# State space layer: decays scanned from PSUM, rows expanded from fp32 by 32-row matmuls

**Profiler page.** The page is one execution under the profiler, slowest core; times in us unless marked ns, Lnnn a source line. Parts: engine busy times, 40 slices in busy tenths (PEclk is TensorE's granted clock), DMA queues, the critical chain, the costliest instruction groups (busy, mean ns, idle before and its releaser), DMA issues. The chain is left out here.

```text
span 436.8 us, 3925 instructions; the slowest of 8 cores (428.5 to 436.8 us)
## 1 busy us (share of the span) xinstructions
PE 283.1 (65%) x1188; PEld 141.2 (32%) x1188; DVE 270.4 (62%) x553; ACT 154.2 (35%) x310; POOL 189.4 (43%) x152
## 2 busy tenths in 40 slices
PE   0991170794576856888869993965455655365993
PEld 0670040341221212323247882421010100044882
DVE  2557031466487794693534499379999999847200
ACT  1174042250333532648724222595222222002220
POOL 2602222089999999920024320007455544521340
PEclk9996595695686996999999997795555555565999
DMA  6997856765700193030000000052310000000000
GB/s 167 319 206 101 197 147 161 168 130 140 154 5 1 24 210 140 14 100 2 0 1 2 0 2 0 1 145 72 72 26 0 0 0 1 0 0 2 13 12 29
DMA packets 17229, 30.11 MB, mean 69 GB/s; under 512 B 2668, under 2 KB 13052, under 8 KB 16692
## 3 DMA queue, kind: packets, MB, share of 16 engines
q1 hardware_dynamic: 16116, 26.50, 25.8%
q10 hardware_dynamic: 1088, 3.33, 2.4%
HBM read 23.35 MB, written 6.53 MB: 68 GB/s over the span
## 5 line engine op out<-in xcount | busy, mean ns | idle before, releaser
L1223 DVE CUSTOM_DVE_ANT_0 pair<-pair,bias_q 128x640 f32<-128x640 f32 x64 | 52.6, 833 | 41.1 <-PE pair L229 40.7
L229 PE MATMUL pair<-arena 114*128 114x512 bf16 (+1 forms) x128 | 33.3, 356 | 34.5 <-DMA arena<-qk_dram 23.2
L229 PE MATMUL pair<-arena,sel_rep 96*128 96x512 bf16 x64 | 32.3, 610 | 35.2 <-DVE late L1602 32.2
L1322 ACT ACTIVATE arena<-pair 128x512 f32<-128x512 f32 x60 | 34.7, 597 | 40.5 <-DVE pair L1241 32.7
L211 POOL TENSOR_TENSOR arena<-arena 128x256 f32<-128x256 f32 x32 | 20.9, 653 | 42.6 <-ACT arena L204 42.4
L1241 DVE TENSOR_TENSOR pair<-pair,bias_k 128x256 f32<-128x256 f32 (+2 forms) x60 | 28.2, 473 | 16.8 <-PE pair L1167 16.7
L1390 POOL TENSOR_TENSOR late<-late,arena 128x512 f32<-128x512 f32 x20 | 25.7, 1284 | 26.5 <-DVE late L1616 26.5
L1167 PE MATMUL pair<-arena 114*128 114x512 bf16 (+3 forms) x80 | 29.3, 376 | 11.6 <-DVE small L1223 7.8
L229 PEld LDWEIGHTS pair<-arena 114*128 114x128 bf16 x128 | 9.9, 107 | 59.8 <-issue 27.8
L1523 ACT ACTIVATE wqkv<-pair,a_rep 128x512 f32<-128x512 f32 x22 | 15.1, 687 | 37.3 <-DVE late L1616 21.0
L229 PEld LDWEIGHTS pair<-arena,sel_rep 96*128 96x128 bf16 x64 | 6.0, 106 | 67.1 <-DVE late L1602 56.2
(11 more groups left out here) (164 smaller groups left out, 671.0 us busy)
## 6 DMA issues: line engine op xcount, KB each, us to landing
bias_q<-skew_q SPq DMA_DIRECT2D x16, 192.0 KB, 5.2
bias_k<-skew_k SPq DMA_DIRECT2D x16, 144.0 KB, 5.4
arena<-in_x SPq DMA_DIRECT2D x4, 512.0 KB, 14.3
qk_dram<-arena SPq DMA_DIRECT2D x4, 480.0 KB, 7.2
arena<-qk_dram SPq DMA_DIRECT2D x8, 240.0 KB
dd_dram<-arena SPq DMA_DIRECT2D x4, 384.0 KB, 2.9
arena<-dd_dram SPq DMA_DIRECT2D x12, 128.0 KB, 3.0
arena<-qk_dram SPq DMA_DIRECT2D x8, 160.0 KB
```

The source lines that it names most:

```text
L229: last = pe.matmul(out[:, a:min(a + 512, n)], lhsT, rhs[:, a:min(a + 512, n)], start=start, stop=stop)
L1223: dve.tensor_tensor_reduce(out=slot(e)[:, 0:L], in0=slot(e)[:, 0:L], in1=bias_q[:, w0:w0 + L], scale=1.0, scalar=LOWEST, op0=ALU.add, op1= ...
L1322: act.activation(probs[n % NP][:, 0:tokens], slot(e)[:, 0:tokens], ACT.Exp).then_inc(exp_done, 1)
```

**Starting point.**

| what | value |
|---|---|
| time, median of 3 runs | 437.62 us (436.8 to 439.0) |
| the profiled execution, its span (slowest core, core 6) | 436.8 us |
| spans of the even cores 0, 2, 4, 6 | 435.9, 429.1, 436.3, 436.8 us |
| spans of the odd cores 1, 3, 5, 7 | 428.7, 428.5, 432.5, 429.6 us |
| core 6, busy in 300 to 385 us: PE, DVE, ACT, POOL | 44.20, 82.11, 21.56, 41.08 of 85 us |
| granted TensorE clock, 274.5 to 278.0 us and 300 to 385 us | 0.51 and 0.52 |

**Task.**

```python
x, z = split(x_in @ W_in)                      # x_in: (B, L, 256), normalised h
proj = x @ W_x                                 # 256 + 16 + 16 columns
delta = softplus(proj[..., :256] @ W_dt + b_dt)
B_ssm, C_ssm = proj[..., 256:272], proj[..., 272:]
A = -exp(A_log)                                # (256, 16)
h_t[d, n] = exp(delta[t, d] * A[d, n]) * h_{t-1}[d, n] + delta[t, d] * x[t, d] * B_ssm[t, n]
y_t[d]    = sum_n h_t[d, n] * C_ssm[t, n] + x[t, d] * D_param[d]
out = layernorm((y * silu(z)) @ W_out + x_in)
```

**Change tried.** All of PSUM is one tensor of eight 512-column slots: four for decays, three for inputs, one for the sums. Selection matmuls take 32 rows of fp32 delta or delta*x straight from SBUF (contraction 32, row group r), with an fp32 selection matrix that GpSimd widens from bf16 in the attention stage. The split into bf16 parts and both trips through DRAM go. ScalarE writes exp(delta*A) back into its PSUM slot, and the scan reads its decay there. A third of the B multiplies of an even core goes to GpSimd, with a copy out of PSUM by ScalarE ahead of it. An odd core scans the first 512 tokens of each group into one of two buffers, offset so that each group's last state stays, and then the last 128 tokens, four groups to a slot. Work of the second chunk and of silu(z) is placed between units of the scan loop. State buffers lie in the spent attention bias.

```diff
-        pair = [ctx.enter_context(nc.psum_tensor(f"pair{i}", [P, 1024], F32)) for i in range(4)]
+        psum = ctx.enter_context(nc.psum_tensor("psum", [P, 4096], F32))
+        pair = [psum[:, i * 1024:(i + 1) * 1024] for i in range(4)]
...
-        sel_rep = sb("sel_rep", [3 * 32, 4, P], BF16)
+        sel_bits = sb("sel_bits", [P, 4, P], BF16)
+        sel_rep = sb("sel_rep", [P, 4, P])
...
+            pool.wait_ge(prep["late_in"], 16 * (len(prep["small_loads"]) - 1))
+            pool.tensor_copy(prep["sel_rep"][:, :, :], prep["sel_bits"][:, :, :]).then_inc(padded, 1)
...
+    SLOT = 512
+    N_DECAY, N_INPUT = 4, 3
+    sums = psum[:, 7 * SLOT:7 * SLOT + n_out]
+    def decay(u):
+        return psum[:, u % N_DECAY * SLOT:(u % N_DECAY + 1) * SLOT]
+    def input_full(u):
+        at = N_DECAY + u % N_INPUT
+        return psum[:, at * SLOT:(at + 1) * SLOT]
...
+    pack = SLOT // n_out
+    assert first_out in (0, SLOT) and pack in (1, SUB)
+    units = [[n] for n in range(groups)] if first_out else []
+    units += [[c * per_chunk + (i * pack + m) % SUB * NR + (i * pack + m) // SUB for m in range(pack)]
+              if pack > 1 else [c * per_chunk + i] for c in range(KC) for i in range(per_chunk // pack)]
+    n_carried = groups if first_out else 0
...
+    by_pool = [u for u in range(len(units))
+               if (u % 3 == 1 if not first_out else u % 8 != 7 if u < n_carried else u % 2 == 0)]
+    by_dve = [u for u in range(len(units)) if u not in by_pool]
...
+    def carry(n):
+        a = groups // 2 - 1 - n // 2
+        return carries[n % 2][:, a:a + SLOT]
...
-    d_a = [*bufs(w["spent_qkv"], 2), *bufs(w["spent_win"], 1)]
-    N_A = len(d_a)
-    hs = [y_ft[:, 0, :], y_ft[:, 1, :], *squares[1]]
-    NH = len(hs)
...
+    NH, N_BX, N_DX = 8, 3, 4
+    spent = w["spent_bias"]
+    bufs = [spent[:, i * SLOT:(i + 1) * SLOT] for i in range(NH + N_BX + N_DX)]
+    hs, d_bx, d_xb = bufs[:NH], bufs[NH:NH + N_BX], bufs[NH + N_BX:]
...
+            def expand(u, src, to):
+                for n, at in members(u):
+                    c, s, r = split(n)
+                    rows = slice(32 * r, 32 * r + 32)
+                    last = pe.matmul(to[:, at], w["sel_rep"][rows, s, :], src[rows, c, tokens_of(u)],
+                                     start=True, stop=True)
+                return last
+            def expand_decay(u):
+                if u >= N_DECAY:
+                    pe.wait_ge(scan_done, scans_through(u - N_DECAY))
+                elif first_out and u < 2:
+                    pe.wait_ge(taken_dve, 1)
+                elif first_out:
+                    pe.wait_ge(taken_act, taken("x1"))
+                elif u < 2:
+                    pe.wait_ge(taken_dve, u + 1)
+                else:
+                    pe.wait_ge(taken_act, taken(("c", "x1")[u - 2]))
+                if members(u)[0][0] % per_chunk == 0:
+                    pe.wait_ge(d_full, 2 * (members(u)[0][0] // per_chunk) + 1)
+                expand(u, delta, decay(u)).then_inc(decay_ready, 1)
+            def expand_input(u):
+                before = u - N_INPUT
+                if before in by_pool:
+                    pe.wait_ge(input_kept, by_pool.index(before) + 1)
+                elif before in by_dve:
+                    pe.wait_ge(dve_input, by_dve.index(before) + 1)
+                elif u == 0 or first_out and u == 1:
+                    pe.wait_ge(taken_act, taken("b"))
+                elif first_out or u == 1:
+                    pe.wait_ge(taken_dve, 3)
+                if members(u)[0][0] % per_chunk == 0:
+                    pe.wait_ge(d_full, 2 * (members(u)[0][0] // per_chunk) + 2)
+                expand(u, dx, input_full(u)).then_inc(input_ready, 1)
...
+            for kind in ("u0", "x0", "b", "u1"):
+                project(kind)
+            for u in range(len(units)):
+                expand_decay(u)
+                if u == 0:
+                    expand_input(0)
+                if u < last_unit:
+                    expand_input(u + 1)
+                if u in during:
+                    project(during[u])
+                done = u + 1 - n_carried
+                if done % batch_units == 0 and done >= 2 * batch_units:
+                    sum_states(done // batch_units - 2)
...
+            def decays(u):
+                act.wait_ge(decay_ready, u + 1)
+                for n, at in members(u):
+                    c, s, r = split(n)
+                    gd = c * per_chunk + r * SUB + s
+                    act.activation(decay(u)[:, at], decay(u)[:, at], ACT.Exp, scale=w["a_rep"][:, gd:gd + 1])\
+                       .then_inc(decayed, 1)
+            def keep_input(u):
+                if u in by_pool:
+                    i = by_pool.index(u)
+                    act.wait_ge(input_ready, u + 1)
+                    if i >= N_DX:
+                        act.wait_ge(scan_done, scans_through(by_pool[i - N_DX]))
+                    act.activation(scan_input(u), input_full(u), ACT.Copy).then_inc(input_kept, 1)
             take_abs(0)
             take_exp(0)
-            take_squares(0)
-            take_u(0)
-            take("x", 0, xs[:, 0, cols])
+            take_squares(0, range(n_sq))
+            take("b")
             take_abs(1)
-            high_part(0, 0)
             take_exp(1)
...
+            take_squares(1, range(2))
+            for u in range(len(units)):
+                decays(u)
+                if u == 0:
+                    keep_input(0)
+                keep_input(u + 1)
+                if u == 0:
+                    take_squares(1, range(2, n_sq))
+                if u in during:
+                    take(during[u])
+                if u in (7, 8):
...
-            def first_rest(q):
-                dve.wait_ge(high_done, q + 1)
-                dve.tensor_tensor(rest_of(0, q), source(0, q), dpart[:, q, 0, cols], ALU.subtract)\
...
+            def input_of(u):
+                if u in by_dve:
+                    i = by_dve.index(u)
+                    dve.wait_ge(taken_act, taken("b"))
+                    dve.wait_ge(input_ready, u + 1)
+                    if i >= N_BX:
+                        dve.wait_ge(scan_done, scans_through(by_dve[i - N_BX]))
+                    times_b(dve, u, input_full(u)).then_inc(dve_input, 1)
+            def scans(u):
+                if u in by_pool:
+                    dve.wait_ge(pool_input, by_pool.index(u) + 1)
+                else:
+                    dve.wait_ge(dve_input, by_dve.index(u) + 1)
+                kept = u - n_carried
+                if kept >= NH:
+                    dve.wait_ge(y_done, (kept - NH) // batch_units + 1)
+                dve.wait_ge(decayed, scans_through(u))
+                for n, at in members(u):
+                    if u < n_carried:
+                        if n >= 2:
+                            dve.wait_ge(scan_done, n - 1)
+                        to, start = carry(n), 0.0
+                    else:
+                        to, start = states_of(u, at), carry(n)[:, SLOT - 1:SLOT] if n_carried else 0.0
+                        if n_carried:
+                            dve.wait_ge(scan_done, n_carried)
+                    dve.tensor_tensor_scan(to, decay(u)[:, at], scan_input(u)[:, at], start, ALU.mult, ALU.add)\
+                       .then_inc(scan_done, 1)
+            take("u0")
+            take("x0")
+            softplus(0, 1)
             delta_x(0)
...
+            take("u1")
             input_of(0)
...
+            for u in range(len(units)):
+                input_of(u + 1)
+                scans(u)
+                if u == 0:
+                    softplus(1, 3)
+                elif u == 3:
+                    delta_x(1)
+                elif u in (5, 6):
+                    one_more(u - 5)
+                elif u in (10, 11):
+                    silu_z(u - 10)
+                if u == n_carried + (groups // pack) // 2 + batch_units:
...
+                    pool.wait_ge(input_kept, by_pool.index(u) + 1)
+                    times_b(pool, u, scan_input(u)).then_inc(pool_input, 1)
+            AHEAD = 2
+            pool.wait_ge(taken_act, taken("b"))
+            for u in range(AHEAD):
+                input_of(u)
+            for u in range(len(units)):
+                input_of(u + AHEAD)
+                if n_carried <= u < last_unit:
+                    if u == n_carried:
+                        pool.wait_ge(taken_act, taken("c"))
+                    pool.wait_ge(scan_done, scans_through(u))
+                    times_c(pool, u).then_inc(hc_done, 1)
...
-            for c in range(KC):
-                for q in range(2):
-                    sp.wait_ge(parts_done[c], q + 1)
-                    sp.dma_start(dd_dram[q, c * P:(c + 1) * P, :, cols], dpart[:, q, :, cols])\
-                      .then_inc(parts_out[q], 16)
-                if c:
-                    sp.wait_ge(z_done, KC)
-                for q in range(2):
```

(171 more changed lines are left out.)

152 lines of the change are left out of this document (45 added, 107 removed).

**Predicted.** VectorE was taken to bound the slowest, 512-token cores. A way in 12.6 us shorter plus 11.7 us off the scan stretch made 24 us, less 1 to 2 us for TensorE or an odd core: 415 us, range 407 to 424 us.

**Effect.** Run time went up by 2.9%.

| | before | after |
|---|---|---|
| time, median | 438.31 us (436.8 to 443.17, 4 runs) | 450.41 us (447.81 to 452.85, 4 runs) |
| profiled execution, span of the slowest core | 436.8 us (core 6, even) | 451.1 us (core 5, odd) |
| spans of the even cores 0, 2, 4, 6 | 435.9, 429.1, 436.3, 436.8 us | 401.6, 402.0, 403.3, 403.3 us |
| spans of the odd cores 1, 3, 5, 7 | 428.7, 428.5, 432.5, 429.6 us | 444.8, 445.7, 451.1, 446.1 us |

The kernel became slower: ratio 1.0286, 95% interval 1.0222 to 1.0351. The ratio is of fast runs alone and leaves out the 443.17 us, so it is not quite the quotient of the two medians. In the profiled executions the even cores, of which the prediction was worked out, became 27 to 34 us shorter; the odd cores became 16 to 19 us longer and now set the end.

The account below looks back on a forecast made before the run.

Parts of the forecast that it names:

- VectorE bounds the even cores: On 512-token cores, VectorE never rests from the first scan at 299.61 us to the last at 378 us.
- a scan is long because GpSimd's multiply holds up its second SBUF stream: Scan median 1919 ns, shortest 1216 ns: two SBUF streams held up by GpSimd; decay in PSUM leaves one, 1.22 us a scan.
- A scan stretch of 68 us: Scan loop of the 512-token cores: 68 us with waits, against 79.7 us before.
- a first scan 12.6 us sooner: Way in to the scans: without split and DRAM trip, first decay at about 287 us, 12.6 us earlier.
- scans and input multiplies: VectorE in the scan loop: 32 scans at 1.22 us and 21 input multiplies at 0.66 us make 53 us.
- GpSimd's 42 multiplies: GpSimd gets 11 more multiplies of 1.28 us, 42 in all, 54 us: close behind VectorE, not ahead.
- The odd cores save about 20 us by the same argument: Odd cores, 4 to 8 us shorter before, save about 20 us like the 512-token cores and could set the end.
- took 1 to 2 us for it: Deduction from the 24 us total saving, for TensorE or for an odd core setting the end.
- Four fp32 matmuls took 3.62 us, so two expansions a unit and the sums cost 1.9 us if nothing overlaps: TensorE in the scan loop: 1.9 us a unit without overlap, above VectorE's 1.6 to 1.7 us; row groups may overlap.
- the 3 to 5 us named for TensorE: Time given back over the last 20 units if TensorE's expansions and sums do not overlap.
- The strongest way to the other side: PSUM scans stay 1.9 us, 32-row matmuls 1.8 us each, TensorE 3.8 us a unit: about 466 us; slower given 0.03.

**Why the prediction was wrong.**

The prediction was 415 us, with a range of 407 to 424 us; the kernel took 450.4 us.

**The main cause of the measured 450.4 us.** The cores that deliver the last 128 tokens must scan all 640. The change gives them two passes, 512 tokens of every group and then the last 128, four groups to a unit. The first pass takes 56.6 us on the slowest core, and the second 42.9 us, 5.4 us a unit; before, one pass over all 640 tokens took 74.3 us there, and now the two take 99.5 us. Two causes were shown by undoing them. The sum of a unit's states stood ahead of the next expansions in TensorE's queue and waited for GpSimd: with the sum one unit later the pass took 31.4 us and the kernel 438.0 us. And TensorE itself spent 3.09 us a unit on small fp32 expansions, at the half clock (1.2 GHz): with bf16 expansions in that pass alone, which loses precision, the pass took 28.6 us and the kernel 435.3 us. With both the pass took 21.0 us and the kernel 426.6 us, 2.0% below the kernel before (interval 1.1% to 2.9%). So either cause left alone takes the gain away (438.0 and 435.3 us are ties with the kernel before, at 437.2 us), and the two together make the loss. With fp32 kept, the sum later and the expansions of decay and input alternating, the kernel took 434.1 us, 0.5% below the kernel before (interval 0.15% to 0.8%).

Even with both undone the two passes take 77.6 us, more than the 74.3 us before: on these cores the gain lies in the way in to the first scan, 10.1 us shorter, and not in the scans.

Point by point:

- *VectorE bounds the even cores, and a scan is long because GpSimd's multiply holds up its second SBUF stream.* Right. With the decay in PSUM the scans took 1191 to 1224 ns beside a busy GpSimd; with the decay put back into SBUF on those cores, all else as changed, their median was 1922 to 1924 ns on three of them and 1685 ns on the fourth, and the even spans 427.5 to 434.4 us in place of 401.6 to 403.3 us. The Trainium skill, page "SBUF — State Buffer", section "SBUF: two separate sides", says that a VectorE operation with two SBUF inputs and a GpSimd operation that reads SBUF take a shared port pair by an exclusive lock, one waiting for the other. The trace agrees: in the kernel before, a GpSimd multiply ran from 340.48 to 341.74 us, and the scan begun at 340.90 ended at 342.82 us, 1.08 us after it, close to one undisturbed scan (1.21 us).

```profile
340.48 1.26 POOL L1390 TENSOR_TENSOR late<-late,arena 128x512 f32<-128x512 f32 x1 [1.16 <-DVE late L1616]
...
340.90 1.92 DVE L1616 TENSOR_TENSOR_SCAN late<-wqkv,late 128x512 f32<-128x512 f32 x1
```

  In the run with SBUF decays it is also seen the other way round: a scan begun at 285.26 us took 1.22 us, and the GpSimd multiply begun 0.06 us after it took 2.22 us in place of 1.3.
- *A scan stretch of 68 us and a first scan 12.6 us sooner, on an even core.* Right: 66.2 us, and 12.3 us by the distance from the stage's first projection (25.1 to 12.8 us). The terms hold too: scans and input multiplies took 52.2 us of VectorE (forecast 53), and GpSimd's 42 multiplies 55.2 us (forecast 54). The even cores ended at 402 to 403 us, below the range all the same. The way in and the scan stretch gave 25.8 us of core 6's 33.5 us, 5.8 us came from an earlier start of the state space stage, which the forecast did not hold, and 1.9 us from what lies behind the scans.
- *The odd cores save about 20 us by the same argument.* This is the step that failed. They lost 16 to 19 us. The way in did shorten, by 10.1 us on the slowest core, but the scans take 25.2 us longer there. The prediction named the odd cores as ones that could set the end, and took 1 to 2 us for it. No row of an odd core's scans stood behind it; the argument was carried over from cores whose loop the change leaves in one pass. The trace of the kernel before showed that less was to be won: on core 5 two of three groups of scans had a median of 1.48 us, close to their shortest, and the change took 8.3 us off its scans' busy time where it took 21.3 us off core 6's. The 4 to 8 us by which the odd cores were shorter belonged to one execution: over 25 executions of the kernel before, even cores had a median span of 431.0 us and odd ones 430.7 us, and in 8 of them an odd core was the slowest. The diff showed the other shape: 40 units in place of 32, and a sum that comes after every unit (one unit of slack) where the even cores have it after four (four units of slack).
- *Four fp32 matmuls took 3.62 us, so two expansions a unit and the sums cost 1.9 us if nothing overlaps.* Mis-sized by half, and without the sums. A record is one matmul instruction as the profile lists it, and those four are two matmuls: u of one chunk is a product over two 128-row halves. An fp32 matmul of 512 columns thus takes two records, 1.8 us by this row, and two expansions without overlap 3.6 us. The sum of four units took 1.94 us on core 6 at the half clock, 0.5 us a unit more; the prediction took each record for a matmul, so its two expansions came to 1.8 us and left 0.1 us of the 1.9 us for the sums. The even cores were spared because neighbours in different row groups and banks do overlap: four such records took 2.14 us at the half clock in core 5's pass over the first 512 tokens. So TensorE cost core 6 at most the 1.9 us in which VectorE rested (busy for 64.3 of the 66.2 us); of the 3 to 5 us named for TensorE the forecast's own sum had taken only 1 to 2. The units of the second pass on odd cores have four neighbours in one bank and one row group, and took 3.09 us for 16 records.
- *The strongest way to the other side: scans stay at 1.9 us and TensorE sets 3.8 us a unit.* Neither happened where it was placed: on core 6 scans took 1.21 us and a unit 2.1 us. The slower outcome came from TensorE, but on the cores that were not looked at.

**What to carry to other kernels.**

When a program runs differently on different cores, price the change on each kind of core, from that kind's own rows; the slowest kind before need not be the slowest after, and a lead of 4 to 8 us in one execution can be scatter. When work is cut into smaller units, count the records and the places in each engine's queue anew: a wait that had four units of slack may have one. And count fp32 matmuls in records before taking a mean as the price of one.

**What the runs showed of the hardware.**

- How far 32-row fp32 matmuls overlap hangs on their order. With the expansions of decay and input alternating, so that neighbours lie in different banks and different row groups, 16 records of 32 rows by 128 columns took 2.08 us; with four neighbours in one bank and one row group 3.09 us, both at the half clock. The two were changed together, so which of them counts stays open. The Trainium skill, page "TensorEngine Tiling (Array Packing)", section "Gotcha 1: PSUM Pressure", says that different row tiles cannot access one PSUM bank at the same time. No run here shows it, as no two neighbours from different row groups write one bank.
- In bf16 eight such matmuls, eight records, took 0.61 us at the half clock, a fifth of the 3.09 us of the same eight in fp32, sixteen records. They too shared a bank and a row group. Why it is so much less than half stays open.
- TensorE's granted clock stayed at the half level, 1.2 GHz, through stretches in which the engine was never idle. The busy table of core 5 after the change, in its pass over the first 512 tokens, where the records are expansions of 32 rows:

```profile
360.00:370.00 10.00, 10.00 (x35) 6.16 (x31) 9.27 (x10) 7.98 (x14) 7.88 (x7) 0.50 0.00 0
370.00:380.00 10.00, 10.00 (x44) 7.76 (x42) 9.39 (x9) 8.32 (x15) 8.05 (x7) 0.50 0.01 2
```

  On core 6 the 128-row projections ran from 280 to 286 us, before the change, at the full level, 2.4 GHz:

```profile
280.00:286.00 6.00, 6.00 (x15) 2.66 (x14) 5.14 (x8) 5.80 (x11) 0.00 (x0) 1.00 0.00 0
```

  Whether the 32-row form keeps the clock low was not tried.
